# 61 products of the unit matrix in TensorE's pauses of a hybrid block's first slot

**Profile.** One profiled execution on the slowest core, in us unless ns is written; L12 is line 12 of the kernel. 1 busy time (PEld: TensorE's weight loads), 2 busy tenths in 40 slices (PEclk: granted clock), 3 DMA queues, 4 the chain that ended last, 5 costly groups with the idle time before them and its releaser, 6 DMA issues.

```text
span 654.5 us, 12850 instructions
## 1 busy us (share of the span) xinstructions
PE 559.3 (85%) x4352; PEld 422.2 (65%) x4352; DVE 405.5 (62%) x1066; ACT 266.6 (41%) x613; POOL 219.2 (33%) x205
## 2 busy tenths in 40 slices
PE   2657799899998999996897579899999899989596
PEld 2455479576666676675686457866666766657385
DVE  6957585774547854667966467576455774566431
ACT  3211332176651566622321232227664266761142
POOL 6441174201345012454464125510234401345023
PEclk9865799699999999999999579969999999999799
DMA  8000000000000000000001000000000000000000
GB/s 283 12 1 1 3 1 1 2 1 2 2 1 2 2 1 2 1 19 17 2 1 33 6 2 1 1 2 1 2 1 1 2 1 1 2 1 18 4 1 16
DMA packets 6665, 7.32 MB, mean 11 GB/s; under 512 B 696, under 2 KB 5824, under 8 KB 6336
## 3 DMA queue, kind: packets, MB, share of 16 engines
q1 hardware_dynamic: 6592, 6.38, 3.0%
HBM read 5.33 MB, written 1.05 MB: 10 GB/s over the span
## 4 chain that ended last, share of the span: by engine, by line
PE 63%; DVE 19%; issue 11%; ACT 3%; POOL 3%; DVEq 0%; ACTq 0%; POOLq 0%
PE banks L863 13%; PE banks L918 11%; PE banks L730 7%; PE banks L732 5%; PE banks L731 5%; PE banks L903 4%; PE banks L945 4%; PE banks L745 3%; PE banks L725 2%; POOL x L570 1%; PE banks L797 1%; PE banks L819 1%; DVE big L1319 1%; DVE xhat L1066 1%; PE banks L826 1%
## 5 line engine op out<-in xcount | busy, mean ns | idle before, releaser
L863 PE MATMUL banks<-w,big 128*128 128x128 f32 x1024 | 127.0, 277 | 2.4 <-DVE part L1241 1.2
L863 PEld LDWEIGHTS banks<-w,big 128*128 128x128 f32 x1024 | 121.3, 192 | 10.2 <-issue 4.3
L654 ACT ACTIVATE big<-banks,cols 128x512 f32<-128x512 f32 x128 | 86.6, 702 | 89.6 <-PE banks L732 89.5
L570 POOL TENSOR_TENSOR x<-x,big 128x512 f32<-128x512 f32 x32 | 41.6, 1299 | 180.6 <-DVE x L1232 107.3
L730 PE MATMUL banks<-fxh,w1h 128*128 128x512 f32 x128 | 61.4, 480 | 0.1
L570 POOL TENSOR_TENSOR x<-x,part 128x512 f32<-128x512 f32 x28 | 35.8, 1280 | 67.4 <-DVE part L1241 67.2
L918 PE MATMUL banks<-big 128*64 128x512 f32 (+3 forms) x384 | 57.0, 439 | 1.5 <-DVE big L1287 1.4
L575 POOL TENSOR_TENSOR rr<-ssv,mhalf 128x16 f32<-128x16 f32 x16 | 46.6, 2910 | 34.2 <-DVE ssv L1302 34.0
L1294 DVE TENSOR_TENSOR big<-banks,vpre 128x512 f32<-128x512 f32 x32 | 22.1, 691 | 51.1 <-PE banks L918 50.8
L731 PE MATMUL banks<-fxl,w1h 128*128 128x512 f32 x128 | 52.2, 407 | 0.0
L732 PE MATMUL banks<-fxh,w1l 128*128 128x512 f32 x128 | 52.1, 407 | 0.0
(11 more groups left out here) (226 smaller groups left out, 1106.8 us busy)
## 6 DMA issues: line engine op xcount, KB each, us to landing
x<-in_x SPq DMA_DIRECT2D x4, 256.0 KB, 3.1
big<-in_w1L SPq DMA_DIRECT2D x1, 1024.0 KB, 7.0
w<-in_w2L SPq DMA_DIRECT2D x1, 1024.0 KB, 11.4
result<-xout SPq DMA_DIRECT2D x4, 256.0 KB, 2.3
big<-in_WbvT SPq DMA_DIRECT2D x1, 512.0 KB
wbo<-in_WboT SPq DMA_DIRECT2D x1, 512.0 KB
xn<-in_x SPq DMA_DIRECT2D x2, 256.0 KB, 10.9
wa_all<-in_WaT SPq DMA_DIRECT2D x1, 320.0 KB, 4.9
```

The lines of the kernel that those rows point to most:

```text
L570: pool.tensor_tensor(y[:, :, :], x[:, :, :], part[n % 2], ALU.add).then_inc(k.gives("f_acc"), 1)
L654: act.activation(hbuf[:, i % HBUF, :], bank_of(use)[:, :], ACT.Relu, bias=b1c[:, i:i + 1]).then_inc(drained(use), 1)
L863: ins = mm(bank_of(use)[:, cs(c)], hbuf[:, i % HBUF, cs(c)], w2[:, i, :], start=(i == 2 * n), stop=(i > 2 * n))
```

**Old kernel.**

| what | value |
|---|---|
| median of 3 runs | 654.6 us (654.46 to 655.63) |
| the profiled execution | 656.28 us, span 654.5 us |
| granted TensorE clock, mean of the span | 0.927 |
| TensorE matmul busy | 559.3 us (85%) |
| VectorE busy | 405.5 us (62%) |
| TensorE idle until its first work | 10.01 us |
| its pauses until 54 us, of over 1 us | 2.25, 2.29, 1.63, 1.20, 2.49, 1.12, 2.77, 1.69 us |
| readout `a_y` (lines 816 and 819) | from 50.17 to 54.70 us |
| output projection `a_out` (line 826) | from 56.37 us, 2.08 us |

**Computes.**

```python
xx = jnp.pad(x, ((0, 0), (1, 0), (0, 0)))[:, :-1]
xq = x * mix_q + xx * (1.0 - mix_q)          # the same for k, v, g
q, k, v = xq @ Wq.T, xk @ Wk.T, xv @ Wv.T
g = sigmoid(xg @ Wg.T)
q_exp, k_exp = exp(rmsnorm(q, norm_scale)), exp(rmsnorm(k, norm_scale))
w = exp(-exp(time_decay)).reshape(H, D)
# per token: A = w * A + k v^T;  z = w * z + k;  S = q A;  Z = z
att = g * S / sum(q * Z)
x = x + att @ Wo.T                           # x above is layernorm(x)
```

**Modification.** Eight runs of 12, 7, 13, 5, 6, 3, 9 and 6 products are put into TensorE's sequence in the first slot. Each product multiplies the unit matrix (128 by 128, 32-bit floats) with itself into the first 128 columns of bank 7, waits for nothing but the unit matrix at the very start, signals nobody, and is read by nobody; the first user of bank 7 comes in the next slot and starts anew. The other engines have no work in these steps. The digits of the `first` string give the phase that takes its next step.

```diff
@@ -129,14 +129,15 @@
 
 BANK_USES, BANK_COUNT = bank_uses()
 
-STEPS_S = ["s_mask", "s_pow", "s_w0", "s_lo0", "s_w1", "s_lo1", "s_w2", "s_lo2", "s_end"]
+STEPS_S = ["s_run12", "s_mask", "s_run7", "s_pow", "s_w0", "s_run13", "s_lo0", "s_run5",
+           "s_run6", "s_w1", "s_run3", "s_run9", "s_run6", "s_lo1", "s_w2", "s_lo2", "s_end"]
 
 
 PHASES = {"first": ((STEPS_M, 0), (STEPS_A, 0), (STEPS_S, 0), (STEPS_M, 1)), "a1_f0": ((STEPS_A, 1), (STEPS_F, 0), (STEPS_N, 0)),
           "b0_f1": ((STEPS_B, 0), (STEPS_F, 1), (STEPS_N, 1)), "b1_g0": ((STEPS_B, 1), (STEPS_F, 0), (STEPS_M, 0)),
           "a0_g1": ((STEPS_A, 0), (STEPS_F, 1), (STEPS_M, 1)), "g1": ((STEPS_F, 1),)}
 TURNS = {
-    "first": "0200122111213111111111121111132123212",
+    "first": "202002122121121231111111211121212112132123212",
     "a1_f0": "001111011011101100111010001011011101001111111110010022020",
     "b0_f1": "1010000001000010011101010110000101000111000101110000010000101100110000111000011010000000000002000002"
              "0002000",
@@ -714,6 +715,11 @@
             mm = pe.matmul
             pe.wait_ge(S("ident"), 1)
 
+            def s_run(n):
+
+                for _ in range(n):
+                    mm(bank[7][:, 0:P], ident[:, :], ident[:, :], start=True, stop=True)
+
             def s_end():
                 pe.wait_ge(S("setup_done"), 1)
                 pe.wait_ge(S("w2_in"), 16)
@@ -946,7 +952,7 @@
                 if p == NPAIR - 1:
                     ins.then_inc(filled("b_o"), 1)
 
-            run(k, pe, {"s_end": s_end, "m_xT": m_xT, "n_xT": n_xT, "a_proj": a_proj, "a_scale": a_scale, "a_qkT": a_qkT, "a_lags": a_lags, "a_den": a_den, "a_kends": a_kends,
+            run(k, pe, {"s_run": s_run, "s_end": s_end, "m_xT": m_xT, "n_xT": n_xT, "a_proj": a_proj, "a_scale": a_scale, "a_qkT": a_qkT, "a_lags": a_lags, "a_den": a_den, "a_kends": a_kends,
                         "a_level": a_level, "a_state": a_state, "a_y": a_y, "a_out": a_out,
                         "f_xT": f_xT, "f_logits": f_logits, "f_gT": f_gT, "f_tile": f_tile, "f_bias": f_bias, "f_moe": f_moe,
                         "b_qk": b_qk, "b_v": b_v, "b_vp": b_vp, "b_s": b_s, "b_av": b_av, "b_ss": b_ss,
```

**Outcome.** The kernel now needs 1.0% less time.

The changed kernel takes 647.46 us (647.21 to 649.38), against 654.53 us for the kernel before: a ratio of 0.9897, with a 95% interval of 0.9873 to 0.9921. The prediction was 647.5 us.

A forecast was written before the change was run, and what follows sets the result against it. The prediction took the first slot's dependent chain, alternating between TensorE at half pace and VectorE, as the bound. Its terms summed to 9.7 us, of which about 7 us would arrive: 647.5 us, range 643.0 to 653.0 us.

The forecast's parts named there:

- levels 2 and 3: First slot's chain, 64 products: 3.69 us at half pace; with level 4 granted full pace, predicted 1.75 us shorter.
- level 4: First slot's chain, after levels 2 and 3: predicted 1.0 us shorter if TensorE holds clock 1.00.
- readout: First slot, 50.17 to 54.70 us in the kernel before: predicted 2.2 us shorter if TensorE holds clock 1.00.
- up to levels 0 and 1: First slot before 34 us: the warmer first projection was predicted to give only some 0.6 us.
- levels 0 and 1 and state products: First slot's chain: levels 0 and 1 predicted 0.6 us shorter if TensorE holds clock 1.00.
- output projection and handover: First slot, output projection: predicted 1.0 us shorter if TensorE holds clock 1.00.
- second row's projection: A projection of 5.48 us: predicted 2.5 us shorter if the clock outlasts the slot, expected to gain only partly.
- VectorE is nearly solid until 34 us, so a warm first projection brings little: First slot before 34 us: VectorE's queue nearly solid, so the warmer first projection gives only some 0.6 us.
- A dip or two stay, and about 7 of 9.7 us arrive: Of the full sum of 9.7 us, about 7 us was expected to arrive, with a clock dip or two staying.
- At full pace the runs about fill their pauses: First slot: runs of 7, 13, 5, 6, 3, 9 and 6 products about fill pauses of 1.1 to 2.8 us.
- What counts is whether TensorE, kept busy, holds the clock: First slot: the path shortens if TensorE, kept busy, holds granted clock 1.00 from 22 to 60 us.
- The other side, 662 us by products at half pace that overrun their pauses: First slot: clock stays half, products cost 0.46 us each, delay chain up to 8 us; slower by over 0.2%: chance 0.11.

**Why the prediction was right, and where single steps missed.**

**The main cause.** The added products keep TensorE at work in the pauses of the one dependent chain of the first slot, and the granted clock under that chain is 1.00 (2.4 GHz) in place of 0.50 (1.2 GHz): from 39 to 54 us the trace shows 0.50 before and 1.00 after. The chain's parts shorten accordingly: levels 2 and 3 (64 products of the scan over tokens) from 3.69 to 2.01 us, level 4 (32 more) from 1.98 to 1.12, the readout from 4.53 (50.17 to 54.70 us) to 2.68 (46.93 to 49.61 us), the output projection from 2.08 to 1.16. These are 5.3 us together; the first product of the next slot, of its expert router, starts 6.6 us earlier (62.79 against 69.40 us). The time fell by 7.1 us, from 654.53 to 647.46 us.

It is not that instructions stand in the queue: with the same 61 products cut to 8 columns each, the clock stood at 0.50 from 42 to 64 us in the trace and the kernel took 658.63 us beside 655.11 us for the kernel before. It is not the early warm-up: with the first 32 products alone (all before 22 us) it took 654.76 us, and level 4 and the readout kept half pace. With the last 18 alone (from 37 to 50 us) it took 647.32 us beside 655.11.

**The sum.** Leads are differences of start times, before less after; each term is the growth of the lead over its part.

| part | predicted | measured |
|---|---|---|
| up to levels 0 and 1 (34.79, 34.20 us) | 0.6 us | 0.6 us |
| levels 0 and 1 and state products | 0.6 us | 0.2 us |
| levels 2 and 3 | 1.75 us | 1.6 us |
| level 4 | 1.0 us | 0.8 us |
| readout | 2.2 us | 1.85 us |
| its eviction to the output projection | none | -0.2 us |
| output projection and handover | 1.0 us | 0.85 us |
| second row's projection | 2.5 us | 0.85 us |
| all | 9.7 us | 6.6 us |

- *VectorE is nearly solid until 34 us, so a warm first projection brings little*: right. VectorE was busy 9.44 of the 10 us from 20 to 30 us in the kernel before. The projection took 3.50 us in place of 5.46, and only 0.6 us of it arrived.
- *A dip or two stay, and about 7 of 9.7 us arrive*: right in this trace, with 6.6 us. The clock fell at 36 us (0.50 to 39 us), which took most of the first levels' 0.6 us, and again near 56 us, so that the second row's projection took 4.37 us and not half of 5.48. In a second trace of the same kernel the first of these dips was absent, and the lead was 7.2 us. That the forecast of 647.5 us came within 0.1 us of the median is luck: the share that arrives was judged and not added up, and the trace's lead grew from 6.6 to 8.6 us behind the first slot, in dips that the sum does not have.
- *At full pace the runs about fill their pauses*: right for the 13, which took 3.06 us and left a pause of 0.5 us, and from 38 us on, where the 3, 9 and 6 left 0 to 0.6 us. Between, the 5 left 1.8 us and the 6 left 1.2 us. The 7 products before the first projection ran at half pace, 3.20 us, and pushed its start from 13.35 to 13.86 us. The faster projection paid that back.
- *What counts is whether TensorE, kept busy, holds the clock*: too loose. With 8 columns per product TensorE was full in the profile from 42 to 56 us and the clock was 0.50 throughout. There TensorE was kept busy, and the clock did not hold. With only the last 18 whole products it worked from 34.4 us with one gap of 0.3 us, and the clock was back at 1.00 only near 47 us.
- *The other side, 662 us by products at half pace that overrun their pauses*: the mechanism exists. With only the last 18, the run of 9 products took 4.21 us at half pace, and the 18 instructions of the 9 cut products took 4.01 us. With the whole products the clock came back, and the loss stayed away.

The Trainium skill, "TensorE: Matmul & The Clock Gate", section "What's actually happening", says that "the default state is throttled, and activity releases the throttle". The traces agree for whole products: 0.50 under the chain with its pauses, 1.00 with the pauses filled. With the cut products the clock stayed at 0.50 while TensorE was full from 42 to 56 us.

**What stays open.** With the last 18 alone the lead behind the first slot was 3.8 us and the gain in the end 7.8 us by the medians; the rest appeared in slots that are the same in both kernels, where the clock has dips of its own (118 to 128 us in the kernel before: 0.50). With the first 43 alone nearly the same lead, 3.7 us, came to only 2.4 us by the medians, with an interval that includes a ratio of 1. Whether moving the start shortens the later dips steadily or only in some executions was not settled. The kernel before varies by itself: 5 of 30 executions took only 650.0 to 651.7 us, with a mean granted clock of 0.936 to 0.941, where the others had 0.926 to 0.932. Nor was it seen where the kernel with the cut products loses 4 us more at the median than in the execution that was traced; its executions of over 658 us had a mean granted clock of 0.919 to 0.927, the traced one 0.937.

**What to carry to other kernels.**

Where one dependent chain alternates between TensorE and another engine, read TensorE's pace per instruction beside the granted clock: half pace on the path is a price that products nobody reads can win back, if they fit into the pauses at full pace. Take products of full width, since cutting them from 128 to 8 columns made them hardly cheaper here and won nothing. Place them under the chain that sets the end: here 18 of 61, between 37 and 50 us, gave the whole gain (though only 3.8 us of it stood behind the first slot in the trace), and 32 early ones gave none. Then reread the chain, as only the parts that really ran at 1.00 shorten.

**What the runs showed of the hardware.**

- Before the first work the granted clock reads 1.00, and the work still goes at half pace: in the second trace of the whole change the first 24 instructions took 5.49 us, 0.229 us each, where 26 at full pace took 3.06 us, 0.118 us each. So early rows of that column are checked against the pace.
- The same kernel changes pace at different places in different executions: these 24 took 4.56 us in the first trace, and the fall near 36 us was there in one trace and not in the other. The Trainium skill, "TensorE: Matmul & The Clock Gate", section "What's actually happening", says that the monitor's window runs freely and does not start anew with a kernel, so that the point of change varies. The two traces agree that it varies; that the window is the reason no run here shows.
- A product of 8 columns costs about what one of 128 does at half pace (0.223 and 0.234 us per instruction), with weight loads as long (333 ns at the median in both). With such products in the pauses the clock was 0.50 from 42 to 64 us, though TensorE was full to 56 us.
